# Output projection in two halves around the last tile's values, and weights of a later stage loaded during the experts

### What does this kernel compute?

```python
x = x + tanh(g_xattn[0]) * attention0(layernorm(x), ctx_2048, ...)
x = x + tanh(g_ffn[0])   * experts0(layernorm(x), ...)
x = x + tanh(g_xattn[1]) * attention1(layernorm(x), ctx_2048, Wq, bq, Wkv, bkv, Wp, bp)
x = x + tanh(g_ffn[1])   * experts1(layernorm(x), ...)

def attention1(x, cond, Wq, bq, Wkv, bkv, Wp, bp):     # x: 800 rows of 256, cond: 11552 rows of 256, 16 heads of 16
    q = fq_sym((x @ Wq + bq) * scale, axis=-1)          # by heads
    k, v = cond @ Wkv + bkv                             # by heads
    k = fq_sym(k, axis=-1)                              # one scale for a head of a row
    v = fq_sym(v, axis=2)                               # one scale for a column
    attn = fq_unsigned(softmax(q @ k.T), axis=-1)       # 8 bits
    out = (attn @ v), heads side by side: 800 x 256
    return out @ Wp + bp
```

### What does the change do?

The output projection is made in two parts. The first 128 columns of the outputs (heads 0 to 7) are transposed, scaled, multiplied with their rows of the output weights and added to the residual while the last tile is still on its way to TensorE; the other 128 columns follow when the last output is evacuated. Each part has its own PSUM region of two row blocks a bank, so VectorE adds 512 columns at a time, 4 additions a part in place of 7 for the whole. The turned outputs lie in another of the six score buffers.

The loads of `kvq1` (query, key and value weights, biases, and the first six parts of the context) are issued by the experts' stage `moe0`, behind its last load of expert weights. Their tiles, and the area that takes the context, are allocated around `moe0`; `moe0` keeps one buffer `xrest` in place of two and lays `slot_is` and `hid` into memory that is the attention's later.

```diff
@@ -743,7 +743,7 @@
 
 
-def moe0(nc, ident, ones, xres, gate_col, xnT, xrow, gateT, wi, wo):
+def moe0(nc, ident, ones, xres, gate_col, xnT, xrow, gateT, wi, wo, spare, ahead):
...
@@ -756,19 +756,19 @@
         index_weight = sp.sb("index_weight", [P, NT, E0])
         gate = sp.sb("gate", [P, 4, NT, E0])
         small = sp.sb("small", [P, 6, NT])
-        slot_is = sp.sb("slot_is", [P, NT, CAP])
+        slot_is = spare[:, 2 * HC * CAP:(2 * HC + NT) * CAP].rearrange("p (n c) -> p n c", n=NT)
         disp = sp.sb("disp", [P, NT, E0, CAP], BF16)
         before16 = sp.sb("before16", [P, P], BF16)
...
-        xrest = sp.sb("xrest", [P, 2, NT, D])
+        xrest = sp.sb("xrest", [P, NT, D])
         dispT = sp.sb("dispT", [CAP, E0, T])
         xd = sp.sb("xd", [P, DC, E0, CAP])
         wi_t = sp.sb("wi", [P, NS, DC, I0])
         wo_t = sp.sb("wo", [P, NS, HC, D])
-        hid = sp.sb("hid", [P, 2, HC, CAP])
+        hid = spare[:, 0:2 * HC * CAP].rearrange("p (j c s) -> p j c s", j=2, c=HC)
         eo = sp.sb("eo", [CAP, E0, D])
         psum = sp.ps("banks", [P, 6, BANK])
...
@@ -816,6 +816,7 @@
                                    wi[NS * i + j].rearrange("(c p) n -> p c n", p=P)).then_inc(w_in[j], 16)
                     sync.dma_start(wo_t[:, j, :, :],
                                    wo[NS * i + j].rearrange("(c p) n -> p c n", p=P)).then_inc(w_in[j], 16)
+            ahead(sync)
 
         @block.vector
...
@@ -1164,7 +1165,7 @@
-def kvq1(nc, ident, ones, xres, gate_col, bp, xnT, Wq, bq, ctxT, Wkv, bkv, sq, svc, area, vint, kv_in0, v_kept,
+def kvq1(nc, ident, ones, xres, gate_col, xnT, ctxT, sq, svc, area, weights, arrived, vint, kv_in0, v_kept,
          q_dram, k_dram, v_dram):
 
...
@@ -1190,13 +1191,10 @@
     NS = 4
     with ExitStack() as ctx:
         sp = Space(nc, ctx, "kv")
-        w = sp.sb("w", [P, DC, 2 * C])
-        bias = sp.sb("bias", [P, 2 * C])
+        w, wq, bias, qbias, bpb = weights
+        wq_in, w_in, b_in, bp_in, cx_in = arrived
         brest = sp.sb("brest", [P, 2, 2 * C])
         bsplit = sp.sb("bsplit", [P, 2 * C], BF16)
-        wq = sp.sb("wq", [P, DC, C])
-        qbias = sp.sb("qbias", [P, C])
-        bpb = sp.sb("bpb", [P, D])
...
@@ -1240,12 +1237,6 @@
 
         @block.sync
         def _(sync):
-            sync.dma_start(wq[:, :, :], Wq.rearrange("(c p) n -> p c n", p=P)).then_inc(wq_in, 16)
-            sync.dma_start(bias[:, :], bkv.to_broadcast([P, 2 * C])).then_inc(b_in, 16)
-            sync.dma_start(qbias[:, :], bq.to_broadcast([P, C])).then_inc(wq_in, 16)
-            sync.dma_start(bpb[:, :], bp.to_broadcast([P, D])).then_inc(bp_in, 16)
-            sync.dma_start(w[:, :, :], Wkv.rearrange("(c p) n -> p c n", p=P)).then_inc(w_in, 16)
-
             def load(r, m):
                 if r:
                     sync.wait_ge(v_ready, NPAIR * (r - 1) + 2 * m + 2)
@@ -1285,8 +1276,6 @@
                                    ).then_inc(q_stored, 16)
                     sync.dma_start(to[:, (NT - 1) * P:T], qT[:, NT - 1, q4, 0:TR]).then_inc(q_stored, 16)
 
-            for m in range(NM):
-                load(0, m)
             queries()
...
@@ -1541,7 +1530,7 @@
         ln255 = sp.sb("ln255", [P, 1])
         sums = sp.sb("sums", [P, 3, QT1, NR])
         osc = sp.sb("osc", [P, 2, QT1])
-        aoT = sc[:, 0, 0:DC * T].rearrange("p (c t) -> p c t", c=DC)
+        aoT = sc[:, NPAIR - 1, 0:DC * T].rearrange("p (c t) -> p c t", c=DC)
         psum = sp.ps("banks", [P, 8, BANK])
         flat = psum[:, :, :].rearrange("p b n -> p (b n)")
         OB = (6, 7)
@@ -1710,23 +1699,36 @@
                 evacuate(t)
             largest(NTILE - 1)
 
+            def keep_turned(j):
+                c, n0 = j // 2, 4 * (j % 2)
+                w = min(4 * P, T - n0 * P)
+                dve.wait_ge(aot_ready, j + 1)
+                dve.tensor_scalar(aoT[:, c, n0 * P:n0 * P + w], psum[:, j % 2, 0:w], svc[:, c:c + 1], None,
+                                  ALU.mult).then_inc(aot_evac, 1)
+
+            def add_projected(c):
+                for i in range(NT // 2):
+                    dve.wait_ge(res_ready, 4 * c + i + 1)
+                    rows = xres[:, 2 * i:2 * i + 2, :].rearrange("p n d -> p (n d)")
+                    dve.scalar_tensor_tensor(out=rows, in0=psum[:, 2 + i, :], scalar=gate_col, in1=rows,
+                                             op0=ALU.mult, op1=ALU.add).then_inc(res_done, 1)
+                dve.wait_ge(res_ready, 4 * c + 4)
+                if c:
+                    dve.wait_ge(res_done, 4)
+                dve.scalar_tensor_tensor(out=xres[0:TR, NT - 1, :], in0=psum[0:TR, 5, 0:D], scalar=gate_col[0:TR, :],
+                                         in1=xres[0:TR, NT - 1, :], op0=ALU.mult, op1=ALU.add).then_inc(res_done, 1)
+
+            dve.wait_ge(exp_done, NR * (NTILE - 1))
+            keep_turned(0)
+            keep_turned(1)
+            add_projected(0)
             dve.wait_ge(exp_done, NR * NTILE)
             sum_up(len(groups) - 1)
             invert(len(groups) - 1)
             outputs(len(groups) - 1)
-            dve.wait_ge(w_in, 16 * N_WEIGHTS)
-            for j in range(4):
-                c, n0 = j // 2, 4 * (j % 2)
-                w = min(4 * P, T - n0 * P)
-                dve.wait_ge(aot_ready, j + 1)
-                dve.tensor_scalar(aoT[:, c, n0 * P:n0 * P + w], psum[:, j, 0:w], svc[:, c:c + 1], None,
-                                  ALU.mult).then_inc(aot_evac, 1)
-            for n in range(NT):
-                rows = P if n < NT - 1 else TR
-                dve.wait_ge(res_ready, n + 1)
-                dve.scalar_tensor_tensor(out=xres[0:rows, n, :], in0=psum[0:rows, 4 + n % 3, 0:D],
-                                         scalar=gate_col[0:rows, :], in1=xres[0:rows, n, :],
-                                         op0=ALU.mult, op1=ALU.add).then_inc(res_done, 1)
+            keep_turned(2)
+            keep_turned(3)
+            add_projected(1)
 
         @block.tensor
         def _(pe):
@@ -1810,26 +1812,44 @@
                     scores(unit, t, u)
                     if NU * t + u >= VLAG:
                         value_piece(NU * t + u - VLAG)
-            for k in range(NU * NTILE - VLAG, NU * NTILE):
-                value_piece(k)
-
-            pe.wait_ge(o_evac, evacuated[-1])
-            for j in range(4):
+            def turn_outputs(j):
                 c, n0 = j // 2, 4 * (j % 2)
+                if c:
+                    pe.wait_ge(aot_evac, j - 1)
                 for n in range(n0, min(n0 + 4, NT)):
                     rows = P if n < NT - 1 else TR
                     at = (n - n0) * P
-                    mm = pe.transpose(psum[:, j, at:at + rows], ao[0:rows, n, c * P:(c + 1) * P], ident[0:rows, 0:rows])
+                    mm = pe.transpose(psum[:, j % 2, at:at + rows], ao[0:rows, n, c * P:(c + 1) * P], ident[0:rows, 0:rows])
                 mm.then_inc(aot_ready, 1)
-            pe.wait_ge(aot_evac, 4)
-            for n in range(NT):
-                rows = P if n < NT - 1 else TR
-                if n >= 3:
-                    pe.wait_ge(res_done, n - 2)
-                for c in range(DC):
-                    mm = pe.matmul(psum[0:rows, 4 + n % 3, 0:D], aoT[:, c, n * P:n * P + rows], wp[:, c, :],
-                                   start=(c == 0), stop=(c == DC - 1))
-                mm.then_inc(res_ready, 1)
+
+            def project(c):
+                for n in range(NT):
+                    rows = P if n < NT - 1 else TR
+                    at = n % 2 * D
+                    if n % 4 == 0:
+                        pe.wait_ge(aot_evac, 2 * c + n // 4 + 1)
+                    if c and n % 2 == 0:
+                        pe.wait_ge(res_done, n // 2 + 1)
+                    mm = pe.matmul(psum[0:rows, 2 + n // 2, at:at + D], aoT[:, c, n * P:n * P + rows], wp[:, c, :],
+                                   start=True, stop=True)
+                    if n % 2 == 1 or n == NT - 1:
+                        mm.then_inc(res_ready, 1)
+
+            for k in range(NU * NTILE - VLAG, NU * (NTILE - 1)):
+                value_piece(k)
+            half_done = [j for j, g in enumerate(groups) if g[0] == "main" and g[1] == H1 // DC - 1][0]
+            assert all(j < half_done for j, g in enumerate(groups) if g[0] == "left" and g[1] < H1 // DC // 4)
+            pe.wait_ge(a_done, NU * NTILE)
+            pe.wait_ge(o_evac, evacuated[half_done])
+            turn_outputs(0)
+            turn_outputs(1)
+            project(0)
+            for k in range(NU * (NTILE - 1), NU * NTILE):
+                value_piece(k)
+            pe.wait_ge(o_evac, evacuated[-1])
+            turn_outputs(2)
+            turn_outputs(3)
+            project(1)
 
 
...
@@ -1858,16 +1878,35 @@
             layer_norm(nc, "ln0", ident, xres, xnT, x_src=a["x"], g_src=g_src, gates=gates, ahead=queries_ahead)
```

(48 more changed lines are left out.)

### Where does the old version spend its time?

How to read it: one execution, slowest core, us unless ns; L and a number is a source line. 1 busy time by engine, 2 the same in 40 slices (tenths; PEclk the granted TensorE clock), 3 DMA queues, 4 the chain that set the end, 5 groups by cost and what they waited for, 6 DMA issues and landing times. The chain is left out here.

```text
span 3148.2 us, 49631 instructions
## 1 busy us (share of the span) xinstructions
PE 2610.1 (83%) x19521; PEld 1665.6 (53%) x19521; DVE 2395.2 (76%) x3191; ACT 1710.5 (54%) x1821; POOL 1507.0 (48%) x659
## 2 busy tenths in 40 slices
PE   7999999999999997689956667676766776677689
PEld 4666666666666664477742444444444444444456
DVE  6566766567565664428999999999999999999742
ACT  4343334333343332212346888888888888888720
POOL 0123322232222322103325888788888888888710
PEclk9899999999999998799977998999999989998889
DMA  3000000000000000428867897988788868887520
GB/s 136 1 20 2 20 2 20 2 21 19 2 20 2 1 2 2 153 72 206 196 162 147 158 166 141 165 158 155 134 159 155 165 124 155 159 160 139 108 71 11
DMA packets 783145, 290.31 MB, mean 92 GB/s; under 512 B 714688, under 2 KB 764480, under 8 KB 782528
## 3 DMA queue, kind: packets, MB, share of 16 engines
q1 hardware_dynamic: 782912, 287.14, 44.1%
HBM read 95.69 MB, written 20.58 MB: 37 GB/s over the span
## 5 line engine op out<-in xcount | busy, mean ns | idle before, releaser
L1696 DVE CUSTOM_DVE_ANT_0 a_sc<-a_banks,all_sq 128x1536 f32<-128x1536 f32 (+1 forms) x800 | 1278.8, 1654 | 24.3 <-PE a_banks L1742 19.6
L1632 POOL TENSOR_SCALAR a_pt<-a_pp 128x3072 bf16<-128x3072 uint8 x400 | 1091.1, 2751 | 229.8 <-DMA a_pp<-a_pi 209.6
L1650 ACT ACTIVATE a_pi<-a_sc,a_nb 128x2888 uint8<-128x2888 f32 x400 | 1076.0, 2691 | 18.1 <-DMA a_pp<-a_pi 4.4
L1742 PE MATMUL a_banks<-all_area 128*128 128x512 f16 (+1 forms) x2304 | 628.9, 384 | 383.9 <-DVE a_mx L1696 349.9
L311 POOL TENSOR_TENSOR all_big<-all_big 128x2400 f32<-128x2400 f32 x32 | 168.4, 5263 | 888.9 <-ACT all_big L683 888.9
L1779 PEld LDWEIGHTS a_banks<-a_vb,a_pt 128*128 128x128 bf16 (+1 forms) x9216 | 367.0, 97 | 212.5 <-POOL a_pt L1632 38.6
L1742 PEld LDWEIGHTS a_banks<-all_area 128*128 128x128 f16 x2304 | 166.1, 99 | 565.6 <-DVE a_mx L1696 425.4
L1779 PE MATMUL a_banks<-a_vb,a_pt 128*128 128x16 bf16 (+1 forms) x9216 | 381.1, 171 | 27.8 <-POOL a_pt L1632 27.8
L396 PE MATMUL a_banks<-a_QT,a_KT 128*128 128x400 f32 (+1 forms) x768 | 283.9, 523 | 0.7
L410 PE MATMUL a_banks<-all_big,a_V 128*128 128x400 f32 (+1 forms) x768 | 278.9, 509 | 0.0
L543 DVE SCALAR_TENSOR_TENSOR all_big<-a_banks,a_krs,a_mt 128x400 f32<-128x400 f32 (+1 forms) x384 | 241.4, 633 | 46.0 <-PE a_banks L396 34.8
(11 more groups left out here) (253 smaller groups left out, 3021.8 us busy)
## 6 DMA issues: line engine op xcount, KB each, us to landing
a_cx<-in_ctxT SPq DMA_DIRECT2D x8, 1444.0 KB, 6.0
all_area<-k_split SPq DMA_DIRECT2D x64, 180.5 KB, 3.8
a_kl<-k_split SPq DMA_DIRECT2D x16, 722.0 KB, 6.8
k_split<-kv_kT SPq DMA_DIRECT2D x44, 256.0 KB, 3.8
all_area<-in_ctxT SPq DMA_DIRECT2D x20, 512.0 KB, 4.4
m_wi<-in_wi SPq DMA_DIRECT2D x8, 1024.0 KB, 7.6
m_wo<-in_wo SPq DMA_DIRECT2D x8, 1024.0 KB, 10.3
a_pp<-a_pi SPq DMA_TRANSPOSE x400, 3.7
```

What stands on the lines that cost most here:

```text
L1632: pool.tensor_scalar(pt[:, g], pp[:, g].bitcast(U8).rearrange("p b (q s) -> p b s q", s=2), 1.0, 0.0, ALU.mult, ALU.add).then_inc(conv_don ...
L1650: act.activation(pi[:, g, 0:RK], sc[:, (NR * t + g) % NPAIR, :], ACT.Exp, bias=nb[:, t % 2:t % 2 + 1], scale=1.0, accum_out=sums[:, j % 3, ...
L1696: dve.tensor_tensor_reduce(sc[:, (NR * t + g) % NPAIR, UAT[s]:UAT[s] + w], flat[:, s * 3 * BANK:s * 3 * BANK + w], sq[:, column[t]:column[ ...
L1742: mm = pe.matmul(psum[:, b, 0:w], qb[:, par, g, qt * P:(qt + 1) * P], kb[:, par, at:at + w], start=True, stop=True)
```

### What were the times without the change?

| | before |
|---|---|
| time, median of 3 runs | 3144.88 us (3141.72 to 3148.4) |
| the profiled execution's own time | 3149.91 us |
| its span | 3148.2 us |
| TensorE matmuls busy | 2610.1 us, 83% |
| VectorE busy | 2395.2 us, 76% |
| ScalarE busy | 1710.5 us, 54% |
| GpSimd busy | 1507.0 us, 48% |
| mean granted clock of TensorE | 0.933 |

### What happened to the run time?

The kernel needs nearly the same time, 0.36% less.

| | before | after |
|---|---|---|
| time, median | 3144.81 us (3141.72 to 3148.4, 6 runs) | 3135.1 us (3134.22 to 3135.47, 6 runs) |
| ratio after to before | | 0.9964, 95% interval 0.9954 to 0.9974 |
| the profiled execution's own time | 3149.91 us | 3134.48 us |
| its span | 3148.2 us | 3132.7 us |
| TensorE matmuls busy | 2610.1 us | 2612.4 us |

The change is faster by 0.36%. By the medians that is 9.7 us, by the ratio 11.3 us (8.2 to 14.5).

What follows compares the result with a forecast made beforehand. TensorE's waits at two places were taken to lie on the path that sets the end. Gains of 6.9 us (projections' start) and 4.3 us net (attention's end) sum to 11.2 us: 3144.9 becomes 3133.5 us, range 3128.5 to 3139.

Steps and rivals of the forecast that it cites:

- the two places: Where TensorE waits on the path that sets the end: start of the quantised projections, 6.9 us; attention's end, 4.3 us net.
- The start of the projections: Start of the quantised projections: with loads made during the experts, queries start at about 1416.8, not 1423.68; gain 6.9 us.
- What the loads cost: Experts' stage, 1360 to 1404 us: TensorE busy, DMA share 0.00, so the early loads' price there is nothing.
- The early half of the projection: End of the attention: 1.75 us of transposes and some 4.3 us of projections move ahead; 4.3 us net.
- a first evacuation, a wait and a delay of the last values: Attention's end, deductions: first evacuation, wait before the second half, up to 1.5 us sticking out behind the last tile's values.
- The new form: End of the attention: closing additions become four instead of seven and end about 1 us behind the last matmul.

### Why was the prediction right, and which terms were off?

The forecast was 11.2 us less, 3133.5 us in a range of 3128.5 to 3139. The time is 3135.1 us (ratio 0.9964, interval 0.9954 to 0.9974, for a kernel before of 3144.8 us). Direction, the two places and their order of size were right. The start of the projections came as reasoned; at the end of the attention two terms of the sum were off in opposite ways, so the closeness there is in part luck.

**Main cause.** One wait of TensorE at the start of a stage is gone, another at the end of a stage is filled with work that used to come behind it, and no engine does less work. The block of queries, keys and values begins with its first matmul and not with a wait for the query bias: from its first instruction to its first key matmul it takes 9.14 us for 16.08, a gain of 6.94 us. Half of the output projection lies in the wait for the last tile: from the last output's evacuation (VectorE's copy of it out of PSUM) to the next layer norm it takes 9.62 us for 14.48, a gain of 4.86 us. The parts alone measured ratios of 0.9980 (0.9971 to 0.9989) for the loads and 0.9985 (0.9976 to 0.9994) for the projection, whose product is 0.9965.

**The start of the projections, forecast 6.9 us, measured 6.94.** It was worked out from the first query matmul of the kernel before, which starts 7.08 us into its block when the query bias has landed, and from the stage behind it, in which TensorE is busy for 97.00 of 97 us. Here this stage moved as a whole: from the first key matmul to the first tile's maximum it took 244.4 to 244.5 us in every kernel tried, early or late.

**What the loads cost, forecast nothing, measured nothing.** The experts' stage took 143.74 us before and 143.73 us after. Its DMA share in the last 44 us ahead of the next layer norm was 0.00 before, and the added loads took it to 0.21.

**Which loads mattered was not asked.** The forecast credited "the loads" as a whole. With the 3.5 MB of key and value weights and context put back the kernel took 3135.73 us, the same as the changed one (3136.12 us on that chip), for these are needed only behind the 9 us of queries. With the 0.8 MB of query weights and biases put back instead, the first key matmul came 13.37 us into the block, 4.2 us later than in the changed kernel. That kernel took 3139.33 us where the one before took 3148.83 (ratio 0.9974, interval 0.9964 to 0.9983). By the ratios it is some 3 us behind the changed one (0.9964) and not 4.2 us; in its trace the end of the attention, whose code is that of the changed kernel, was 1.67 us shorter at a higher granted clock.

**The early half of the projection, forecast 4.3 us net, measured 4.86.** Two terms were mis-sized, and they nearly cancel. The forecast moved 1.75 us of transposes and 4.3 us of projections ahead and took off the difference to 4.3 us net, some 1.75 us, for a first evacuation, a wait and a delay of the last values. The transposes behind the last output went from 3.50 to 1.77 us, as forecast. The projections went from 8.63 to 5.82 us, which is 2.81 us and not 4.3. Nothing had to be taken off: the forecast let up to 1.5 us of the early half stick out behind the last tile's values, and none did. From the last tile's maximum to its output's evacuation it is 19.40 us in both traces, and what lies outside the matmuls behind it went from 2.35 to 2.02 us.

The early half took 6.7 us (2961.69 to 2968.38) and not 8. TensorE's granted clock, the share of its full 2.4 GHz that it was allowed, rose on the way: it is 0.64 on average from 2961.00 to 2968.30 us, where the forecast had 0.50 throughout. The pieces that had waited ran in 2.42 us, with 1.14 us left before GpSimd delivered the last one.

**The new form, forecast as a small help, measured as none.** With the same halves and the same wide additions (four a half), but both halves behind the last output, the ratio to the kernel before was 0.9979 (0.997 to 0.9988), that of the loads alone, and TensorE left 2.49 us outside its matmuls for 2.35 before. The gain is the overlap. The last addition ended 0.51 us behind the last matmul before and 0.62 us after, so four wide additions in place of seven bring the end no closer.

**Why the projections gave 2.81 us and not 4.3.** All matmuls behind the last output went from 12.13 to 7.60 us, not to 6.07, because what is left runs mostly at the slow clock. Before, 10 of the 28 projection matmuls took over 600 ns and most of the others 379 ns. After, 11 of the 14 that are left took over 600 ns. So it was fast ones that went, and half of the instructions was less than half of the time.

**Medians and stages.** The two stages give 11.8 us and the medians 9.7 and 10.3 us on two chips. The kernel before spreads over 3141.7 to 3153 us, the traces' first 1260 us over 1258.1 to 1260.7, and the tiles over 1285.4 to 1288.5. The interval of the ratio, 8.2 to 14.5 us, holds both. What makes those two stages vary stays open.

### What carries over to other kernels?

At the start of a stage, look for the operand that the first matmul waits for, and load only that ahead: here 0.8 MB brought all of the 6.9 us, and 3.5 MB beside it nothing. Where an engine waits between the late pieces of a stream, work that needs only the earlier ones can go there. Here it ran past the first late pieces and cost nothing, as the piled-up ones were worked off (2.42 us) before the last one arrived (1.14 us later). Halve the time of such work by the rates of the part that stays behind, and not by the average: here the part that stays is the slow one. Price such moves from stages between fixed marks: of 15.5 us between two spans, 3.6 us lay in stages whose code had not changed.

### What did the runs show of the hardware?

**Loads took longer with others issued behind them.** A bias of 128 KB took 6.0 us from issue to landing with 3.5 MB issued behind it and 3.9 us with nothing behind it; one of 256 KB took 4.3 and 3.6 us. In the kernel with the projection in halves alone, which has the 3.5 MB behind them too, they took 5.8 and 4.0 us. At the start of the stage this makes 1.8 to 2.0 us: the first query matmul came after 7.08 and 6.81 us in two kernels with the 3.5 MB behind (the one before and the one with halves alone), and after 5.05 us in the one without. The figures without the 3.5 MB are those of one trace, and how the later loads slow the earlier ones stays open. The Trainium skill (DMA: Bandwidth & Descriptors, Queues, rings and completion order) states that each DMA engine consumes descriptors in ring order, and that a later one may still finish its write before an earlier one. No run here shows the order inside an engine; the traces show only that being issued first did not keep the first loads at the 3.6 and 3.9 us that they took without the 3.5 MB.

**The same matmuls take different times at the end of the attention.** With the same code for the attention the stretch from the last output's evacuation to the next layer norm took 9.62, 9.59, 9.46, 9.14 and 7.95 us. The shortest is from the kernel with the 0.8 MB of small loads put back (stretch, us, busy PE, PEld, DVE, ACT, POOL, PEclk, DMA share, GB/s):

```profile
2980.17:2988.12 7.95, 5.92 (x21) 4.13 (x21) 4.08 (x8) 0.00 (x0) 0.00 (x0) 0.79 0.00 0
```

The 21 matmul instructions took 5.92 us at this mean granted clock of 0.79, and 7.60 us at 0.65 in the changed kernel's stretch of 9.62 us. These 1.68 us are the whole difference of the two stretches, 9.62 - 7.95 = 1.67 us. The windows of the changed kernel from its early half on show the course of the clock:

```profile
2961.00:2968.30 7.30, 7.05 (x45) 5.23 (x43) 3.11 (x5) 3.86 (x4) 7.30 (x3) 0.64 0.84 158
```

```profile
2968.30:2972.70 4.40, 3.26 (x97) 2.92 (x96) 0.97 (x4) 0.00 (x0) 3.51 (x2) 1.00 0.01 4
```

```profile
2972.70:2977.00 4.30, 3.77 (x13) 2.94 (x13) 1.44 (x3) 0.00 (x0) 0.00 (x0) 0.55 0.00 0
2977.00:2982.40 5.40, 3.84 (x11) 2.39 (x9) 2.65 (x5) 0.00 (x0) 0.00 (x0) 0.73 0.00 0
```

It is at the full 2.4 GHz (1.00) while the piled-up values run. It falls to about the 1.2 GHz level (0.55) behind TensorE's wait for the last quarter and that quarter's 0.85 us of matmuls, and rises again in the projection. How early it rises differs from run to run: of the 14 projection matmuls, 11 took over 600 ns in the changed kernel, 10 in its second trace and 4 in the kernel with the small loads put back. The Trainium skill (TensorE: Matmul & The Clock Gate, Part 1: The HAM clock gate) states that the throttled state is the default, that activity releases it, and that the number of slow matmuls differs from run to run of one kernel. The traces agree with the last of these, 11 and 10 for the same kernel. In each the clock rises while TensorE runs the projection's matmuls; which state is the default no run here shows.
